# Tokens of a block in order e, f, t, and layer-norm factors read back a slot later

**Profile.** How to read it: one execution, slowest core, us unless ns; L and a number is a source line. 1 busy time by engine, 2 the same in 40 slices (tenths; PEclk the granted TensorE clock), 3 DMA queues, 4 the chain that set the end, 5 groups by cost and what they waited for, 6 DMA issues and landing times.

```text
span 835.0 us, 14726 instructions
## 1 busy us (share of the span) xinstructions
PE 742.1 (89%) x3403; PEld 454.0 (54%) x3403; DVE 670.1 (80%) x1123; ACT 496.4 (59%) x811; POOL 155.3 (19%) x94
## 2 busy tenths in 40 slices
PE   7799999899999999989999999999999659999900
PEld 7788888788888534334343434344343226566500
DVE  5957999999825678778888788888787758888898
ACT  5327565344444756666767676767676438887810
POOL 0000000000000022223232323232232310049800
PEclk9999999999999999999999999999999959999965
DMA  9886566556666343443434344443433243019995
GB/s 383 283 301 161 163 161 155 127 152 162 163 163 162 99 125 117 131 137 127 140 126 139 127 138 135 130 135 130 146 120 138 90 158 144 1 65 354 346 353 213
DMA packets 66218, 137.77 MB, mean 165 GB/s; under 512 B 15632, under 2 KB 15760, under 8 KB 64912
## 3 DMA queue, kind: packets, MB, share of 16 engines
q1 hardware_dynamic: 66192, 137.48, 50.8%
HBM read 103.62 MB, written 33.82 MB: 165 GB/s over the span
## 4 chain that ended last, share of the span: by engine, by line
PE 30%; SPq 20%; DVE 16%; DMA 16%; issue 13%; POOL 2%; ACT 2%; DVEq 0%; ACTq 0%; POOLq 0%
PE bank_h L1101 16%; DMA r_dram<-r_turn 13%; PE bank_h L1196 10%; SPq L397 6%; SPq L393 5%; DVE arena L702 4%; DVE conv_acc L702 3%; SPq L387 3%; SPq L381 3%; POOL arena L505 2%; DVE arena L323 2%; DVE field L323 2%; SPq L354 2%; PE bank_w L1070 1%; DMA arena<-r_dram 1%
## 5 line engine op out<-in xcount | busy, mean ns | idle before, releaser
L1101 PE MATMUL bank_h<-field,arena 128*128 (+1 forms) x1024 | 224.4, 380 | 4.0 <-ACT arena L560 3.7
L1101 PEld LDWEIGHTS bank_h<-field,arena 128*128 128x128 f32 x1024 | 193.1, 189 | 34.3 <-issue 5.6
L505 POOL TENSOR_TENSOR arena<-t_var,half 128x8 f32<-128x8 f32 x64 | 105.2, 1643 | 562.9 <-DVE t_var L905 562.9
L614 ACT ACTIVATE arena<-bank_h,b_all 128x1024 f32<-128x1024 f32 x128 | 135.1, 1114 | 0.0
L1142 PE MATMUL bank_h<-y_t,w_c 64*128 64x512 f32 x512 | 127.3, 615 | 0.8 <-ACT arena L614 0.8
L557 ACT ACTIVATE field<-bank_h,dwb 128x256 f32 (+1 forms) x128 | 61.1, 478 | 111.9 <-PE bank_h L1101 111.9
L1157 PE MATMUL bank_o<-arena,w_s 128*64 128x512 f32 x512 | 124.0, 605 | 0.1
L628 ACT ACTIVATE arena<-bank_t 128x512 f32<-128x512 f32 x64 | 38.2, 597 | 125.9 <-DVE t_sum L921 125.9
L987 DVE SCALAR_TENSOR_TENSOR bank_h<-field,bn,bank_h 128x256 f32<-128x256 f32 (+1 forms) x228 | 93.9, 464 | 16.3 <-PE bank_h L1196 15.7
L1150 PE MATMUL bank_w<-arena,w_diag 128*128 128x512 f32 x128 | 74.7, 666 | 25.1 <-DVE arena L933 17.6
L641 ACT ACTIVATE field<-bank_w 128x512 f32 (+1 forms) x64 | 73.0, 1141 | 9.2 <-DVE bn_parts L959 9.2
(11 more groups left out here) (121 smaller groups left out, 861.8 us busy)
## 6 DMA issues: line engine op xcount, KB each, us to landing
arena<-in_taps SPq DMA_DIRECT2D x256, 137.0 KB, 2.9
arena<-in_x_blocks SPq DMA_DIRECT2D x64, 256.0 KB, 3.3
t_dram<-arena SPq DMA_DIRECT2D x64, 256.0 KB, 3.3
arena<-r_dram SPq DMA_DIRECT2D x128, 128.0 KB, 2.9
field<-in_xa SPq DMA_DIRECT2D x6, 2080.0 KB, 16.0
arena<-t_dram SPq DMA_DIRECT2D x24, 512.0 KB, 5.4
out<-arena SPq DMA_DIRECT2D x24, 512.0 KB, 3.9
field<-in_xa SPq DMA_DIRECT2D x4, 1040.0 KB, 7.8
```

The source lines that it names most:

```text
L505: pool.tensor_tensor(r, t_var[:, (k - 5) % 4, :].rearrange("p (t g) -> p t g", g=2), half[:].rearrange("p (t g) -> p t g", g=2), ALU.pow). ...
L614: nc.scalar.activation(hidden[:, kk % 2, q, :], bank_h[q][:], ACT.Gelu_apprx_tanh, bias=b1_all[:, q:q + 1]).then_inc(gelu_done, 1)
L1101: last = pe.matmul(conv_out[j], tap_ring[:, j, s * TAP_STEP:s * TAP_STEP + P], shifted(s)[:, 2 * m:2 * m + 2, c, 0:ROWS2], start=(s == 0), ...
```

**Old kernel.**

- median of 3 runs: 836.72 us (835.9 to 836.78)
- the profiled execution: 836.86 us, span 835.0 us
- TensorE (PE) busy: 742.1 us (89%)
- VectorE (DVE) busy: 670.1 us (80%)
- ScalarE (ACT) busy: 496.4 us (59%)
- GpSimd (POOL) busy: 155.3 us (19%)
- DMA: 137.77 MB, mean 165 GB/s
- GB/s in the last five fortieths of the span: 65, 354, 346, 353, 213
- chain of waits that ended last: PE 30%, SyncE's queue 20%, DVE 16%, DMA 16%

**Reference program.**

```python
# x: (4, 64, 256, 64), float32
x = x + conv_ref(ln_c(x), ...)      # 7x7 depthwise conv, layer norm over channels,
                                    # 64 -> 256, gelu, 256 -> 64, times ls
t = to_tokens(x)                    # (B, T*F, C)
def ffn(x):                         # x = ln_t(t), layer norm over C
    Wx = einsum('bti,hi->bth', x, W)
    Wx = (Wx - mean) * rsqrt(var + 1e-5) * gamma + beta     # mean, var over all rows
    def step(yt, wx_t):             # a scan over the T*F = 16384 tokens
        yt = sigmoid(wx_t + yt @ V.T)
        return yt, yt
    return scan(step, 0, Wx)
x = from_tokens(t + ffn(ln_t(t)))
```

**Modification.** The 512 columns of a block were ordered t, e, f; they are now e, f, t, in x_blocks (on the host), in the token tiles, in Wx and in the output, and only the scaled y stays in order t. ScalarE's copy out of bank_y, which read bank_y as (t, f, e) and wrote (t, e, f), now writes (e, f, t) front to back and reads PSUM with t innermost. The copy of Wx into the field and the additions of the states now have t innermost, four neighbouring columns of the field, where f was innermost, a slot of 130 columns apart. Apart from this, SyncE reads the factors back one slot after it stores them, r_dram has 4 buffers for 2, and the product with W and the copy after it move from 7 to 8 slots behind.

```diff
@@ -103,7 +103,7 @@
             return ctx.enter_context(nc.semaphore(name))
 
         t_dram = nc.dram_tensor("t_dram", [OUT_TILES, P, OUT_COLS], F32).ap()
-        r_dram = nc.dram_tensor("r_dram", [2, 2 * BT, P], F32).ap()
+        r_dram = nc.dram_tensor("r_dram", [4, 2 * BT, P], F32).ap()
         t_blocks = t_dram.rearrange("j p (h n) -> j h p n", n=BLOCK)
         tap_windows = bass.AP(tensor=taps.tensor, offset=0, ap=[[2 * TAP_ROW, C], [TAP_ROW, 2], [2, F], [1, TAP_WIDTH]])
 
@@ -254,18 +254,18 @@
         def block_cols(n):
             return n // PAIR_BLOCKS, (n % PAIR_BLOCKS) * BT
 
-        LAST = BLOCKS + 7
+        LAST = BLOCKS + 8
         LOOP_FROM, LOOP_TO = 2 * T_RING, BLOCKS
         AHEAD = 2
         LATE_SUM, LATE_VAR, LATE_ROOT, LATE_INVERSE = 2, 3, 4, 5
 
         def wx_block(u):
 
-            return u - 7
+            return u - 8
 
         def ring(n, k, size):
 
-            return (n if isinstance(n, int) else k - 7) % size
+            return (n if isinstance(n, int) else k) % size
 
         def slots(eng, body):
 
@@ -313,14 +313,15 @@
                 return early_square
             return square1[:, n % 3 if n < 2 * PIECES else n % 2]
 
-        states = field[:, 1:1 + B * REGION].rearrange("p (m e f q) -> p m q e f", m=NP, e=2, f=F)
+        states = field[:, 1:1 + B * REGION].rearrange("p (m x q) -> p m x q", m=NP, q=SLOT)
         PAIR_TILES = OUT_TILES // NP
         RING_TILES = OUT_TILES - LATE_TILES
 
         def add_states(eng, tile, m, j):
 
-            at = tile.rearrange("p (t e f) -> p t e f", e=2, f=F)
-            return eng.tensor_tensor(at, at, states[:, m, bass.ds(j * OUT_T2, OUT_T2), :, :], ALU.add)
+            at = tile.rearrange("p (n x t) -> p n x t", n=TILE_BLOCKS, t=BT)
+            y = states[:, m, :, bass.ds(j * OUT_T2, OUT_T2)].rearrange("p x (n t) -> p n x t", t=BT)
+            return eng.tensor_tensor(at, at, y, ALU.add)
 
         block = ctx.enter_context(nc.Block())
 
@@ -390,13 +391,18 @@
                     sp.wait_ge(r_turned, n + 1)
                     for j in range(P // R_COLS):
                         at = j * R_COLS
-                        sp.dma_start(r_dram[k % 2, :, at:at + R_COLS], r_turn[at:at + 2 * BT, k % 2, :]).then_inc(
+                        sp.dma_start(r_dram[(k - 6) % 4, :, at:at + R_COLS], r_turn[at:at + 2 * BT, k % 2, :]).then_inc(
                             r_out[k % 2], 16)
-                    sp.wait_ge(r_out[k % 2], (n // 2) * 64 + 64)
+                n = u - 7
+                if has(n):
+                    kk = (k - 7) % 4
+                    if not has(n + 1):
+                        sp.wait_ge(t_normed, n - 1)
+                    sp.wait_ge(r_out[kk % 2], (n // 2) * 64 + 64)
                     for g in range(2):
-                        sp.dma_start(r_wide[g * C:(g + 1) * C, k % 2, :],
-                                     r_dram[k % 2, g * BT:(g + 1) * BT, :].rearrange("t p -> (t p)").partition_broadcast(C)
-                                     ).then_inc(r_in[k % 2], 16)
+                        sp.dma_start(r_wide[g * C:(g + 1) * C, kk % 2, :],
+                                     r_dram[kk, g * BT:(g + 1) * BT, :].rearrange("t p -> (t p)").partition_broadcast(C)
+                                     ).then_inc(r_in[kk % 2], 16)
             slots(sp, blocks)
 
             for k in range(T_RING):
@@ -473,10 +479,10 @@
 
         def turned(bank):
 
-            return bank.rearrange("p (t f e) -> p t e f", t=BT, e=2)
+            return bank.rearrange("p (t f e) -> p e f t", t=BT, e=2)
 
         def in_order(tile):
-            return tile.rearrange("p (t e f) -> p t e f", t=BT, e=2)
+            return tile.rearrange("p (e f t) -> p e f t", t=BT, e=2)
 
         def widen(r):
 
@@ -637,9 +643,8 @@
 
             def keep_wx(bank, m, t2):
 
-                dst = field[:, 1:1 + B * REGION].rearrange("p (m e f q) -> p m q e f", m=NP, e=2, f=F)
-                return nc.scalar.activation(dst[:, m, bass.ds(t2, BT), :, :],
-                                            bank[:].rearrange("p (t e f) -> p t e f", t=BT, e=2), ACT.Copy)
+                return nc.scalar.activation(states[:, m, :, bass.ds(t2, BT)],
+                                            bank[:].rearrange("p (x t) -> p x t", t=BT), ACT.Copy)
 
             slots(act, blocks)
             keep_last = block_cols(BLOCKS - 1)
@@ -1265,7 +1270,7 @@
                     at = shift * TAP_STEP + 2 * (F - 1 - K // 2) + o
                     taps[:, e, at:at + 2 * K:2] = w[:, 0, ky, ::-1]
 
-    x_blocks = np.ascontiguousarray(x.reshape(NP, P, PAIR_BLOCKS, BLOCK).transpose(0, 2, 1, 3)).reshape(BLOCKS, P, BLOCK)
+    x_blocks = np.ascontiguousarray(x.reshape(NP, P, PAIR_BLOCKS, BT, P).transpose(0, 2, 1, 4, 3)).reshape(BLOCKS, P, BLOCK)
     arrays = {
         "xa": xa.reshape(B, P, REGION), "x_blocks": x_blocks, "taps": taps, "dw_b": a["L0_conv_dw_b"], "ln_g": a["L0_conv_ln_g"],
         "ln_b": a["L0_conv_ln_b"], "w1t": np.ascontiguousarray(a["L0_conv_w1"].T), "b1": a["L0_conv_b1"],
@@ -1279,5 +1284,5 @@
     out = nc.dram_tensor("out", [OUT_TILES, P, OUT_COLS], F32, kind="ExternalOutput").ap()
     build(nc, *args, out)
     r = run_bass_kernel_spmd(nc, [{f"in_{n}": v for n, v in arrays.items()}], core_ids=[0])
-    tiles = r.results[0]["out"].reshape(NP, OUT_TILES // NP, P, OUT_COLS)
-    return np.ascontiguousarray(tiles.transpose(0, 2, 1, 3)).reshape(x.shape)
+    tiles = r.results[0]["out"].reshape(NP, OUT_TILES // NP, P, TILE_BLOCKS, P, BT)
+    return np.ascontiguousarray(tiles.transpose(0, 2, 1, 3, 5, 4)).reshape(x.shape)
```

**Effect.** Change in run time: -3.0%.

The changed kernel takes 811.07 us (median of 4 runs, 809.62 to 811.68) against 836.31 us for the kernel before on the same chip (833.84 to 836.78): 0.970 of it, 95% interval 0.968 to 0.973. The prediction was 824 us, with a range of 814 to 832: the direction was right, the gain twice what was forecast.

A forecast was written before the change was run, and what follows sets the result against it. The prediction took the kernel, where the factors change, to be bound by TensorE with little slack. Its terms summed as 8 - 1 + 1 + 5 = 13 us, from 836.7 to about 824 us, range 814 to 832.

The forecast's parts named there:

- 8 us in the blocks: Block stretch: reading the factors back a slot later gains 8 of the 11.1 us TensorE waits for the multiply outside the drain.
- 1 us lost: Drain: the added slot is short there, since only the last blocks are left in it; 1 us charged.
- 1 us won in the drain: Drain: ScalarE's shorter copy to the field gives about 1 us.
- 5 us at the end: Last 16 additions of the states: 1.3 us each instead of 2.0, 11 us less on VectorE, of which 5 come through.
- the wrong row: TensorE's wait for the multiplied block, 17.6 us in all, 6.5 of it in the drain after 640 us.
- The copy into the field: ScalarE's copy to the field: with runs of four, 0.7 us expected instead of 1.14 us.
- The copy of y: ScalarE's copy of y: reads with a long stride and may rise from 0.66 to 1.1 us.
- DMA at 350 GB/s: End: 16 stores of 524 KB need about 24 us at 350 GB/s, and the late loads share the DMA engines.

**Why the prediction missed the size.**

The forecast was 13 us less, the sum of 8 us in the blocks, 1 us lost and 1 us won in the drain, and 5 us at the end. In the traces it was 25.2 us less: 15.7 us in the blocks and 12.8 us at the end, less 1.6 us in the drain, 1.0 us in the recurrence and 0.7 us ahead of the blocks, where the kernels do the same. Two terms failed: the one of the blocks, which was sized from the wrong row, and the one of the end, where DMA was expected to hold back most of the gain and did not.

**The main cause of the gain in the blocks is SyncE's queue, and it was seen but priced too low.** The prediction said that taking the wait for the store out of SyncE's queue would give the factors' round trip slack, and counted 8 us. It gave 15.7 us between block 0 and block 60. With the read-back a slot later alone, the 57 slots from block 3 on took 325.77 us, 5.715 each, against 339.6 us, and the kernel 824.97 us against 838.58 us; with the order of the tokens alone the slots took 340.85 us. SyncE's own waits between 400 and 500 us, of the kernel before:

```profile
SPq L397 <- DMA r_dram<-r_turn: 34.1, 17, 2.4
```

and of the changed kernel:

```profile
SPq L382 <- DVE arena L959: 30.7, 17, 2.0
```

Before, SyncE waited 34.1 / 17 = 2.0 us a slot for the landing of the store it had just issued, and for nothing else. Afterwards it waits 30.7 / 17 = 1.8 us a slot for VectorE to finish a token tile, which sets the buffer of the next load free: it is ahead. What is left for its eight issues is the same in both, 5.96 - 2.0 and 5.715 - 1.8, 3.9 to 4.0 us. So before, its issues and the landing made a round of 5.96 us, longer than TensorE's 5.715 us of work. A kernel in which only the added slot was given, with the store's wait left in SyncE's queue, was no faster (832.49 against 833.11 us). It ran evenly for 19 slots, used the slack up, and was at 5.93 us a slot from block 50 on. The slot alone is worth something in the blocks: from block 3 to block 60 this kernel took 331.2 us, 8.4 us less than before, where the later read saved 13.8 us. But with SyncE then some 6 us behind, 4.9 us of that went in the drain and 1.7 us in the recurrence. So the slot of slack is not enough by itself; the stalls end, and the gain stays, when the wait is out of the queue. The wait moved without the added slot was not tried.

**What failed in the sum was the row taken for its size.** The prediction took TensorE's wait for the multiply, 17.6 us, less 6.5 us in the drain, and then cut the remaining 11.1 us to 8. All of it came, and 4.6 us more. The windows show 12.3 us idle before and none after. Of the other 3.4 us, which the profile counted as busy, 1.0 us is one product with W that has moved behind block 60 (65.0 us of them in the stretch before, 64.0 us after). The other products add up to the same before and after, to 0.1 us by line, so the rest, 2.4 us, is overlap: rows of neighbouring matmuls overlap where no stall parts them. The better estimate was on the timeline: a slot without a stall took 5.71 us, the mean was 5.96, and 57 x 0.25 = 14 us; these 57 slots gave 13.8 us.

**ScalarE's copies went as forecast, or better.** The copy into the field fell from 1.14 to 0.72 us (forecast 0.7). The copy of y was expected to rise towards 1.1 us because of its long stride in PSUM; it takes 0.60 us, 0.66 before, and it is the order that makes it shorter (0.60 us with the order alone, 0.66 us with the later read alone). Neither moved the slots: the kernel with the order alone has the short copies and slots of 5.98 us.

**The drain was forecast at no net change, and cost 1.6 us.** The drain is the stretch from block 60 to the aggregation of the statistics. With the later read alone it was 1.8 us longer (33.04 against 31.20 us), where 1 us was charged, and the shorter copy gave 0.5 us (30.69 us with the order alone), where 1 us was counted. One more product of 2.05 us at half clock, with the statistics and the copy behind it, falls behind the last transposition. The granted clock also lay at 0.5 for longer ahead of the aggregation, 20.0 us for 13.4 us, and in the changed kernel TensorE had been busy for 2.23 of the 4 us from 640 to 644 us, ahead of the fall at 645.8 us.

**The end gave 12.8 us where 5 were counted.** The term was built as 11 us less on VectorE, of which DMA at 350 GB/s would let 5 through. Both numbers were off. An addition fell from 2.0 to 1.2 us, not to 1.3: 16 x 0.8 = 12.8 us, which is the whole gain. With the new order alone the end was as short (25.59 us), with the later read alone as long as before (38.42 us). And the DMA engines did not limit it. The 350 GB/s had been read from wide slices in which they were not what the kernel waited for: before, a window of GpSimd's stage of additions looks like this

```profile
782.00:786.00 4.00, 3.75 (x16) 2.15 (x15) 3.33 (x9) 3.43 (x8) 4.00 (x2) 1.00 1.00 371
```

and one of the changed kernel like this:

```profile
764.00:768.00 4.00, 3.73 (x17) 2.14 (x15) 3.32 (x9) 3.29 (x8) 4.00 (x2) 1.00 1.03 421
```

The share of the DMA engines reads 1.00 in the one and 1.03 in the other, and yet 371 and 421 GB/s flow. The trace of the kernel before had a higher rate in it, just behind its late loads, and the changed kernel keeps one up at its end; VectorE is busy without a gap in both:

```profile
802.00:806.00 4.00, 0.00 (x0) 0.00 (x0) 4.00 (x3) 0.00 (x0) 0.00 (x0) 0.50 1.03 417
...
792.00:796.00 4.00, 0.00 (x0) 0.00 (x0) 4.00 (x4) 0.00 (x0) 0.00 (x0) 0.50 1.03 407
```

GpSimd is busy without a gap in the first two windows, and its additions became faster too, one every 2.48 us for 2.87 (before and after):

```profile
L323 POOL TENSOR_TENSOR arena<-arena,field 128x1024 f32<-128x1024 f32 x16 | 45.9, 2924 | 57.8 <-DVE arena L1007 57.8
...
L324 POOL TENSOR_TENSOR arena<-arena,field 128x1024 f32<-128x1024 f32 x16 | 39.6, 2549 | 58.7 <-DVE arena L1012 58.7
```

With this the late loads, of the last eight tiles of t, begin 13.0 us ahead of VectorE's additions, not 6.6 us. When the changed kernel's loads were held back to 7.8 us, the end grew by 2.3 us: part of the gain at the end depends on GpSimd's faster additions. The flag, VectorE's last result, is ready 1.8 us ahead of the end in both kernels and was 4.1 us ahead where the loads were held back; so it is VectorE's chain that sets the end, before and after. But the margin is now thin: the last addition ends at 803.35 us and the flag, with VectorE's comparisons and reductions between, at 808.0 us, while the transfers still run at 397 GB/s from 806 to 807 us and at 37 GB/s in the microsecond behind it. Additions shorter still would soon have met the DMA engines.

The direct cause of the shorter additions and copies is the run of four neighbouring columns, 16 bytes, where every element of 4 bytes lay 520 bytes from the last: nothing else in these additions and in the copy to the field changed. The Trainium skill, in "SBUF — State Buffer" under "Door 1: The DMA port swizzle", describes 16-byte lines in SBUF: accesses within a line go at full speed, and each that crosses to a new one pays. The trace agrees: 2.0 against 1.2 us for 1024 columns on VectorE, 1.14 against 0.72 us for 512 on ScalarE, 2.87 against 2.48 us on GpSimd. The runs begin 520 bytes apart, so that their places in such lines shift by 8 bytes from one run to the next and at most every second run lies in one line: the gain did not need more. What runs of two or of eight would give was not tried.

**The recurrence is 1.0 us longer** (118.47 against 117.51 us), which the prediction did not have. It is there in each kernel with the added slot (118.5 to 119.3 us, 118.58 us with the later read alone) and not with the order alone (117.41 us). The granted clock comes back to 1.00 about 7.3 us after the aggregation of the statistics instead of 7.1 us, which can be a small part of it. The rest stays open.

**What to carry to other kernels.**

A queue that issues transfers in program order and waits in line for one of its own to land has a period of its own: its issues plus the landing. Compare this period with the busiest engine's work per round. Where it is longer, a deeper pipeline alone delays the stalls and leaves the queue behind at the drain; issuing what depends on the landing one round later removes it. For the size of such a gain take the mean round less a round without a stall, times the rounds, not the idle row of the waiting engine. A rate seen in a stage need not be the ceiling of the DMA engines where something else in the stage is busy all the time: here 350 GB/s was read, and 402 to 422 GB/s flowed elsewhere.

**What the runs showed of the hardware.**

- ScalarE read PSUM with 512 bytes between neighbouring elements no slower than with 8 bytes: 599 ns for 128 x 512, against 658 ns (596 ns with the order alone, 664 ns with the later read alone). The Trainium skill, in "PSUM — Partial Sum Buffer" under "Specifications (TRN2)", has lines of 8 bytes there and says that patterns that are not contiguous slow matmuls; this was a read by ScalarE, and it was not slowed.
- GpSimd, too, gains from runs of 16 bytes in SBUF: an addition of 128 x 1024 every 2.48 us instead of 2.87 us.
- The DMA engines held 417 to 422 GB/s, in transfers of 524 KB, over windows of 4 us from 788 to 804 us in the kernel with the late loads held back.
- A product with W, two matmuls of 512 columns, took 2.05 us in the drain, at a granted clock of 0.5 (1.2 GHz), against 1.1 us at 1.00. TensorE was busy for 5.7 of the 12 us from 652 to 664 us of the changed kernel. Work that moves into a drain is paid at that price.
